# Slice attention in one phase, one-hots transposed two tiles sooner, a finer wait in the maxima, the experts' bias on VectorE, the result stored by the last projection

## The chip, the core and the metric

The kernel runs on one core of a Trainium2 chip. The metric is the device time of one execution in microseconds (us), the median of several; lower is better. Each engine (PE is TensorE, DVE is VectorE, ACT is ScalarE, POOL is GpSimd, SP is SyncE, which here only issues transfers) has its own instruction queue, and they meet through semaphores.

## The reference

Four graph layers, each with a feed-forward layer behind it, on N = 3125 nodes of 256 features and 53,125 edges sorted by target node. All is float32. Five places matter here:

```
# layer 1 experts: top-2 of 8, per (token, expert)
h = gelu((LN(x)*ln_g + ln_b) @ W1 + b1);  y = h @ W2 + b2
# layer 2 GAT, 4 heads: attention score per edge, softmax over the edges of a target
seg_max = segment_max(att, dst);  exps = exp(att - seg_max[dst])
out = segment_sum(x_proj[src] * exps / denom[dst], dst) + bias
# layer 3 feed-forward ("slice attention", 8 heads of 64 slices)
fx = LN(x) @ W_fx + b_fx;  w = softmax_g((LN(x) @ W_x + b_x) @ W_slice / temp)
token = (w^T fx) / (sum_n w + 1e-5)
V = attention(token) @ W_out;  x = x + w @ V + b_out
```

## The kernel before

The program is a chain of phases (`Phase`); an all-engine barrier closes each, so that no phase overlaps the next. The nodes stand as T = 25 tiles of P = 125 rows; the edges as NT = 440 tiles of 128, in NG = 55 groups of B = 8. Within a phase the order of each engine is written out by hand.

- **Experts of layer 1** (`experts1`): 56 tiles of 128 rows. Per tile PE does the first layer (L1930), transposes (L1922, L1939), the second layer (L1948), and then one product of a row of ones with the expert's bias row (L1950) into the same sum `pO`; DVE copies `pO` to `ys` (L1999). The bias rows `b2s` are loaded to one partition at the phase's start, ahead of all else that waits for `s_row`.
- **Maxima of layer 2** (`gnn2_maxima`): POOL gathers a row per edge (L2183, 440 indirect transfers), SP loads one-hots and stores the gathered rows, ACT makes masks for heads 0 and 1 (L2203), and DVE updates the running maxima `large`: head 2, head 3 (two instructions, L2239), then heads 0 and 1 together (L2243). All three updates of a tile go to a block that depends on the data, so before its first one DVE waits until all three of the tile before have landed (`s_top`, 3k). Per group `scores` (L2227) adds what was gathered; it waits for the group's gathers.
- **Weighted sums of layer 2** (`gnn2_sum`): per group PE turns the one-hots of group g+2 in two halves (`turn`, L2389), DVE copies each half to `OT` (`turned`, L2434), PE spreads target scores with `OT` (`bring`, 16 instructions, 8 columns wide, L2398), DVE makes the scores (L2441 to L2445), ACT and DVE (`weigh`, L2451) weight the gathered rows, PE sums them by target (`sums`, L2410) and DVE adds each tile's sum to `acc` (`add`, L2462). PE does `bring(g+1)` at the head of group g; it needs both halves of `OT` of g+1. The halves are turned behind tiles 2 and 5 and copied behind adds 3 and 6.
- **Slice attention** (`ffn3`): two runs of `project` over all 25 tiles (weights WS into SW, then WF into FX; L596, L620, L668, L629, L686), `softmax3` over the whole of SW (five passes, L3118 to L3129), `ffn3_tokens` (L3147), the small `ffn3_attention`, a last `project` that adds into X (L676), and `store_result`, one transfer of X (3,125 KB, L3315).

## Time and profile before

| | |
|---|---|
| runs | 7283.85 us median of 3 (7265.26 to 7295.03) |
| profiled execution | 7269.87 us; span 7268.1 us |
| granted TensorE clock, mean over the span | 0.776 |

The span is the time from the first to the last instruction in the trace; the execution's own time is 1.8 us longer. A clock of 1.00 is TensorE's full speed (2.4 GHz), 0.50 its lower level (1.2 GHz). A matmul in float32 shows as two instructions. Since phases don't overlap, the time is the sum of the phases, and each is read by itself.

### The profile page before, as it was taken

To read this page: it belongs to the slowest core of one execution; us is meant where nothing else is said; L and a number is where in the kernel's file an instruction comes from. 1 tells how busy PE (TensorE), PEld (TensorE's weight loads), DVE (VectorE), ACT (ScalarE), POOL (GpSimd) and SP (SyncE) were. 2 spreads that over 40 slices of the span, in tenths; PEclk is the share of its full clock that TensorE was granted. 3 is DMA by queue.
4 is the path that set the end of the run, shared out by engine and by line. 5 is a ranking of instruction groups with operands and counts; after the bars stand their busy time and mean duration, and the time that the engine had idled before them with its cause. 6 is when DMAs were issued, how large, how long until landed. Compare 5 with 4: busy or idle time off the path is not lost. (4 is left out here: it accounts for less than half of the span.)

```text
span 7268.1 us, 76177 instructions
## 1 busy us (share of the span) xinstructions
PE 4210.3 (58%) x16520; PEld 2935.3 (40%) x16521; DVE 3779.6 (52%) x8642; ACT 2499.9 (34%) x7374; POOL 2934.6 (40%) x2794
## 2 busy tenths in 40 slices
PE   1001776285487678865995200188699956666366
PEld 1001444253354344443663100177577734444234
DVE  7222777303566666654212477777711247776752
ACT  1001555210344334432431366444333334443121
POOL 4777777102277557720113377400000018886000
PEclk8555666597799899976997555588799968888677
DMA  3104222121366545532001688555200015555000
GB/s 110 36 21 42 51 51 45 48 90 58 102 203 212 152 134 159 161 83 93 30 30 49 145 267 266 186 183 178 84 18 13 5 66 193 199 192 163 7 0 21
DMA packets 457319, 753.23 MB, mean 104 GB/s; under 512 B 249165, under 2 KB 323848, under 8 KB 428825
## 3 DMA queue, kind: packets, MB, share of 16 engines
q1 hardware_dynamic: 324251, 456.13, 19.3%
q0 software_dynamic: 132736, 293.55, 15.1%
q8 instruction: 101, 1.65, 0.1%
q14 instruction: 231, 1.89, 0.1%
HBM read 551.31 MB, written 197.96 MB: 103 GB/s over the span
## 5 line engine op out<-in xcount | busy, mean ns | idle before, releaser
L2815 POOL DMA_INDIRECT sum_G<-table,hdr x440 | 596.4, 1355 | 1449.9 <-POOLq L62 1316.1
L1190 POOL DMA_INDIRECT conv_G<-table,hdr x880 | 833.4, 947 | 515.9 <-POOLq L62 222.6
L1314 PE MATMUL conv_pS<-conv_G,conv_OH 128*125 128x256 f32 x1760 | 554.6, 419 | 261.8 <-issue 153.1
L1264 DVE TENSOR_TENSOR g_acc<-conv_pS,g_acc 125x256 f32 x880 | 372.7, 424 | 419.2 <-PE conv_pS L1314 414.9
L1217 ACT ACTIVATE conv_G<-conv_G,hdr 128x256 f32<-128x256 f32 x880 | 417.4, 503 | 418.3 <-DMA conv_G<-table,hdr 415.3
L823 POOL DMA_INDIRECT att_G<-table,hdr x440 | 475.4, 1080 | 144.7 <-issue 138.6
L2183 POOL DMA_INDIRECT max_G<-table,hdr x440 | 416.3, 946 | 232.1 <-issue 139.3
L499 POOL DMA_INDIRECT sorted_rows<-front_pay,front_sl x416 | 419.6, 1009 | 209.2 <-issue 126.5
L1314 PEld LDWEIGHTS conv_pS<-conv_G,conv_OH 128*125 128x125 f32 x1760 | 294.1, 194 | 517.9 <-issue 305.5
L1017 PE MATMUL att_pS<-att_Wt,att_OH 128*125 128x261 f32 x880 | 384.9, 596 | 158.2 <-DVE att_Wt L898 142.3
L2844 PE MATMUL sum_pS<-sum_M,sum_OH 128*125 128x256 f32 x880 | 310.3, 438 | 282.6 <-DVE g_acc L2893 261.1
L2829 ACT ACTIVATE sum_PQ<-sum_PQ,hdr 128x64 f32<-128x64 f32 x1320 | 321.1, 334 | 437.2 <-DVE sum_PQ L2874 437.2
L2214 PE MATMUL max_pS<-ident,max_large 128*125 128x128 f32 x100 | 17.6, 325 | 614.7 <-DVE max_large L2243 613.3
L620 PE MATMUL project_pT<-ident,project_xt 125*128 125x125 f32 x750 | 172.1, 327 | 344.2 <-DVE project_xt L662 176.8
L2203 ACT ACTIVATE max_msk<-max_OH,g_U 128x125 f32<-128x125 f32 x880 | 301.5, 391 | 198.1 <-DVE max_large L2243 169.6
L2239 DVE SCALAR_TENSOR_TENSOR max_large<-max_OH,g_U,max_large 128x125 f32 x880 | 277.4, 355 | 153.5 <-DVE max_large L2243 109.2
L1017 PEld LDWEIGHTS att_pS<-att_Wt,att_OH 128*125 128x125 f32 x880 | 234.5, 289 | 275.0 <-issue 171.0
L1000 PE MATMUL att_pT<-ident,att_gm 128*4 128x128 f32 x55 | 22.7, 413 | 536.7 <-DVE att_gm L866 536.7
L2844 PEld LDWEIGHTS sum_pS<-sum_M,sum_OH 128*125 128x125 f32 x880 | 176.1, 214 | 359.4 <-DVE g_acc L2893 265.2
L987 ACT ACTIVATE att_Wt<-att_M,att_Wt 128x64 f32<-128x64 f32 x1320 | 321.1, 334 | 0.1
L2686 DVE SCALAR_TENSOR_TENSOR X<-exp_pY,f_gates,X 125x256 f32 x200 | 96.8, 484 | 420.6 <-PE exp_pY L2583 359.9
L2846 PE MATMUL sum_pS<-sum_PQ,sum_OH 128*125 128x256 f32 x880 | 293.4, 418 | 0.0
(534 smaller groups left out, 9965.1 us busy)
## 6 DMA issues: line engine op xcount, KB each, us to landing
gathered<-max_G SPq DMA_DIRECT2D x55, 1040.0 KB, 7.1
sum_G<-gathered SPq DMA_DIRECT2D x55, 1040.0 KB, 4.9
paths<-conv_TP SPq DMA_DIRECT2D x55, 1024.0 KB, 4.6
sum_TW<-paths SPq DMA_DIRECT2D x55, 1024.0 KB
sum_OH<-onehots SPq DMA_DIRECT2D x110, 500.0 KB, 3.8
onehots<-conv_OH SPq DMA_DIRECT2D x55, 500.0 KB, 3.2
max_OH<-onehots SPq DMA_DIRECT2D x55, 500.0 KB, 4.3
exp_w<-in_L_ffn_w SPq DMA_DIRECT2D x16, 1024.0 KB
```

What stands on the lines that cost most here:

```text
L499: pool.indirect_dma_start(out=sorted_rows, out_offset=bass.IndirectOffsetOnAxis(ap=sls[j][0:lanes, t:t + 1], axis=0), in_=pays[j][0:lanes, ...
L823: pool.indirect_dma_start(out=G[g % 2][:, t * F0:(t + 1) * F0], out_offset=None, in_=table, in_offset=bass.IndirectOffsetOnAxis(ap=hdr[:, ...
L987: done = act.activation(w3[:, t, h * A0:h * A0 + HD], messages(g)[:, t, 0:HD], ACT.Copy, scale=w3[:, t, h * A0 + HD:(h + 1) * A0])
L1017: pe.matmul(pS[k % RP][0:P, 0:S0], OH[g % 2][:, t * P:(t + 1) * P], weighted(g)[:, t, :], start=True, stop=True).then_inc(s_mm, 1)
L1190: pool.indirect_dma_start(out=G[u][:], out_offset=None, in_=table, in_offset=bass.IndirectOffsetOnAxis(ap=hdr[:, k * HB + SRC:k * HB + SRC ...
L1217: act.activation(G[u][:], G[u][:], ACT.Copy, scale=hdr[:, k * HB + WGT:k * HB + WGT + 1]).then_inc(s_wg, 1)
L1264: v.tensor_tensor(a, pS[k % RP][0:P, 0:D], a, ALU.add).then_inc(s_acc, 1)
L1314: pe.matmul(pS[k % RP][0:P, 0:D], OH[g % 2][:, u * P:(u + 1) * P], G[u][:], start=True, stop=True).then_inc(s_mm, 1)
L2183: pool.indirect_dma_start(out=G[g % 3][:, t * R2:(t + 1) * R2], out_offset=None, in_=table, in_offset=bass.IndirectOffsetOnAxis(ap=hdr[:, ...
L2815: pool.indirect_dma_start(out=G[g % 3][:, t * GW:t * GW + D], out_offset=None, in_=table, in_offset=bass.IndirectOffsetOnAxis(ap=hdr[:, k ...
L2829: last = act.activation(rows(PQ, g, PW)[:, t, (a + 2) * C3:(a + 3) * C3], rows(PQ, g, PW)[:, t, 0:C3], ACT.Copy, scale=hdr[:, k * HB + SH ...
L2844: pe.matmul(pS[k % RP][0:P, 0:D], oh, rows(M, g, D)[:, t, :], start=True, stop=False)
```

## The change

Five edits. (1) The experts' bias rows are loaded to all 128 partitions (1,024 KB in place of 8 KB), the PE product with ones is gone, and DVE's copy of `pO` becomes an addition. (2) In the maxima the one wait ahead of a tile's updates becomes three: head 2 waits for head 2 of the tile before, head 3 for head 3, and only the update of heads 0 and 1 for all three. (3) In the weighted sums the halves are turned behind tiles 0 and 3 and copied behind adds 1 and 4. (4) Both projections of the slice attention, the softmax and the tokens become one phase, `ffn3_slices`, tile by tile; the feature bias is added at the end to the tokens, for which eight small broadcast loads take the place of one. (5) The last projection stores its own result, five tiles at a time, and the phase `store_result` is gone.

```diff
@@ -582,7 +582,7 @@
                             sp.dma_start(table.rearrange("(t p) f -> p t f", p=P)[:, ds(i * U, U), :],
-                                         out[:, ds(i * (U * F), U * F)].rearrange("p (t f) -> p t f", f=F)
+                                         (out if add_to is None else add_to)[:, ds(i * (U * F), U * F)].rearrange("p (t f) -> p t f", f=F)
                                          [:, :, a:a + table.shape[1]]).then_inc(s_also, 16)
@@ -1826,7 +1826,7 @@
-        b1s, b2s = ph.sb("b1", [128, NE * KF]), ph.sb("b2", [1, NE * D])
+        b1s, b2s = ph.sb("b1", [128, NE * KF]), ph.sb("b2", [128, NE * D])
@@ -1843,7 +1843,7 @@
-                sp.dma_start(b2s[:], b2.rearrange("e d -> (e d)").unsqueeze(0)).then_inc(s_row, 16)
+                sp.dma_start(b2s[:], b2.rearrange("e d -> (e d)").unsqueeze(0).to_broadcast([128, NE * D])).then_inc(s_row, 16)
@@ -1945,10 +1945,9 @@
                     for f in range(KF):
-                        pe.matmul(pO[u % 2][:, 0:D], hT[:, f * 128:(f + 1) * 128],
-                                  W2s[:, ds(e * (KF * D) + f * D, D)], start=(f == 0), stop=False)
-                    pe.matmul(pO[u % 2][:, 0:D], C["ones"][0:1, :], b2s[:, ds(e * D, D)], start=False,
-                              stop=True).then_inc(s_o, 1)
+                        last = pe.matmul(pO[u % 2][:, 0:D], hT[:, f * 128:(f + 1) * 128],
+                                         W2s[:, ds(e * (KF * D) + f * D, D)], start=(f == 0), stop=(f == KF - 1))
+                    last.then_inc(s_o, 1)
@@ -1992,11 +1991,11 @@
-                    v.tensor_copy(ys[u][:], pO[u % 2][:, 0:D]).then_inc(s_oc, 1)
+                    v.tensor_tensor(ys[u][:], pO[u % 2][:, 0:D], b2s[:, ds(e * D, D)], ALU.add).then_inc(s_oc, 1)
@@ -2232,13 +2231,15 @@
                     v.wait_ge(s_pen, k // B + 1)
-                    if k:
-                        v.wait_ge(s_top, 3 * k)
                     for h in range(HA, NH):
+                        if k:
+                            v.wait_ge(s_top, 3 * k - NH + h)
                         a = large[:, ds(b * MW + h * P, P)]
                         v.scalar_tensor_tensor(a, penalty(k), U[:, k * NH + h:k * NH + h + 1], a, ALU.add,
                                                ALU.max).then_inc(s_top, 1)
                     v.wait_ge(s_msk, k + 1)
+                    if k:
+                        v.wait_ge(s_top, 3 * k)
                     a = large[:, ds(b * MW, HA * P)]
@@ -2419,7 +2420,7 @@
                         sums(g, t)
-                        if t in (2, 5) and g + 2 < NG:
+                        if t in (0, 3) and g + 2 < NG:
                             turn(g + 2, t // 3)
@@ -2473,7 +2474,7 @@
                         add(g, t, blocks[t])
-                        if t in (3, 6) and g + 2 < NG:
+                        if t in (1, 4) and g + 2 < NG:
                             turned(g + 2, t // 4)
@@ -3102,64 +3103,151 @@
-def softmax3(nc, L, pairs):
...
+def ffn3_slices(nc, C, X, rstd, nbias, WS, bS, WF, bfb, SW, FX, tok):
+    RX = 2
+    LATE = 2
+    with Phase(nc, "slice3") as ph:
...
+        xt = ph.ring("xt", RX, [P, D])
+        xT = ph.ring("xT", RX, [128, KD * P])
...
+        pT, pL, pF, pS = ph.ps("pT"), ph.ps("pL", 2), ph.ps("pF"), ph.ps("pS", HP)
...
             @block.scalar
             def _(act):
+                def normal(t):
+                    if t >= RX:
+                        act.wait_ge(s_tr, t + 1 - RX)
+                    act.activation(xt[t % RX][:], X[:, t * D:(t + 1) * D], ACT.Identity, bias=nbias[:, t:t + 1],
+                                   scale=rstd[:, t:t + 1]).then_inc(s_norm, 1)
+                for t in range(RX):
+                    normal(t)
+                act.wait_ge(s_one, 1)
+                for t in range(T):
+                    act.wait_ge(s_mf, t + 1)
+                    act.activation(FX[:, t * FXW:(t + 1) * FXW].rearrange("p (h c) -> p h c", c=129)[:, :, 0:128],
+                                   pF[0][0:P, :].rearrange("p (h c) -> p h c", c=128), ACT.Copy).then_inc(s_fe, 1)
+                    if t + RX < T:
+                        normal(t + RX)
+                    act.wait_ge(s_v, t + 1)
+                    act.activation(SW[:, t * IN3:(t + 1) * IN3], SW[:, t * IN3:(t + 1) * IN3], ACT.Exp).then_inc(s_e, 1)
             @block.tensor
             def _(pe):
+                def turn(t):
+                    pe.wait_ge(s_norm, t + 1)
+                    if t:
+                        pe.wait_ge(s_ev, t)
+                    for c in range(KD):
+                        last = pe.transpose(pT[0][:, c * P:(c + 1) * P], xt[t % RX][:, c * 128:(c + 1) * 128],
+                                            C["ident"][0:P, 0:P])
+                    last.then_inc(s_tr, 1)
+                def logits(t):
+                    pe.wait_ge(s_ev, t + 1)
+                    if t == 1:
+                        pe.wait_ge(s_b, 2)
+                    if t >= 2:
+                        pe.wait_ge(s_lo, t - 1)
+                    for c in range(KD):
+                        last = pe.matmul(pL[t % 2][0:P, :], xT[t % RX][:, c * P:(c + 1) * P], WS[:, c * IN3:(c + 1) * IN3],
+                                         start=(c == 0), stop=(c == KD - 1))
+                    last.then_inc(s_ml, 1)
+                def features(t):
+                    if t:
+                        pe.wait_ge(s_fe, t)
+                    for c in range(KD):
+                        last = pe.matmul(pF[0][0:P, :], xT[t % RX][:, c * P:(c + 1) * P], WF[:, c * IN3:(c + 1) * IN3],
+                                         start=(c == 0), stop=(c == KD - 1))
+                    last.then_inc(s_mf, 1)
+                def tokens(t):
+                    pe.wait_ge(s_sw, t + 1)
+                    pe.wait_ge(s_fe, t + 1)
                     for p in range(HP):
                         a, b = t * IN3 + p * 128, t * FXW + p * 129
                         last = pe.matmul(pS[p][:, 0:129], SW[:, a:a + 128], FX[:, b:b + 129], start=(t == 0),
                                          stop=(t == T - 1))
+                    return last
...
+                turn(0)
+                for t in range(T):
+                    if t + 1 < T:
+                        turn(t + 1)
+                    logits(t)
+                    features(t)
+                    if t >= LATE:
+                        tokens(t - LATE)
+                for t in range(T - LATE, T):
+                    last = tokens(t)
                 last.then_inc(s_all, 1)
             @block.vector
             def _(v):
                 ch = Chain(v, s_ch)
                 v.memset(FX[:].rearrange("p (n c) -> p n c", c=129)[:, :, 128:129], 1.0).then_inc(s_one, 1)
...
+                def turned(t):
+                    v.wait_ge(s_tr, t + 1)
+                    if t >= RX:
+                        v.wait_ge(s_mf, t + 1 - RX)
+                    v.tensor_copy(xT[t % RX][:], pT[0][:, 0:KD * P]).then_inc(s_ev, 1)
+                def shifted(t):
+                    v.wait_ge(s_ml, t + 1)
+                    v.tensor_tensor(SW[:, t * IN3:(t + 1) * IN3], pL[t % 2][0:P, :], bias[:], ALU.add).then_inc(s_lo, 1)
+                    v.wait_ge(s_lo, t + 1)
+                    ch(v.tensor_reduce(m[t % 2][:], heads(t), AX, ALU.max))
+                    v.tensor_tensor(heads(t), heads(t), over(m[t % 2][:], sh), ALU.subtract).then_inc(s_v, 1)
+                def weights(t):
+                    v.wait_ge(s_e, t + 1)
+                    ch(v.tensor_reduce(r[t % 2][:], heads(t), AX, ALU.add))
+                    ch(v.reciprocal(r[t % 2][:], r[t % 2][:]))
+                    v.tensor_tensor(heads(t), heads(t), over(r[t % 2][:], sh), ALU.mult).then_inc(s_sw, 1)
+                turned(0)
+                for t in range(T):
+                    if t + 1 < T:
+                        turned(t + 1)
+                    if t:
+                        weights(t - 1)
+                    shifted(t)
+                weights(T - 1)
                 v.wait_ge(s_all, 1)
                 for p in range(HP):
+                    last = v.tensor_copy(nm[:, p:p + 1], pS[p][:, 128:129])
+                ch(last)
+                ch(v.tensor_scalar(rn[:], nm[:], 1e-5, None, ALU.add))
                 ch(v.reciprocal(rn[:], rn[:]))
+                ch(v.tensor_tensor(nm[:], nm[:], rn[:], ALU.mult))
+                for p in range(HP):
+                    last = v.tensor_scalar(add[:, p * G3:(p + 1) * G3], bfb[:, p * G3:(p + 1) * G3], nm[:, p:p + 1], None,
+                                           ALU.mult)
+                ch(last)
                 for p in range(HP):
                     for b in (0, 64):
+                        ch(v.scalar_tensor_tensor(tok[b:b + 64, p * G3:(p + 1) * G3], pS[p][b:b + 64, b:b + 64],
+                                                  rn[b:b + 64, p:p + 1], add[b:b + 64, p * G3:(p + 1) * G3], ALU.mult,
+                                                  ALU.add))
@@ -3289,32 +3377,20 @@
         with ExitStack() as s2:
             sc = lambda n, s: s2.enter_context(nc.sbuf_tensor(f"f3_{n}", s, F32))
             FX, WS, bS = sc("FX", [P, T * FXW]), sc("WS", [128, KD * IN3]), sc("bS", [1, IN3])
-            WF, bF, tok = sc("WF", [128, KD * IN3]), sc("bF", [1, IN3]), sc("tok", [128, HP * G3])
+            WF, bfb, tok = sc("WF", [128, KD * IN3]), sc("bfb", [128, HP * G3]), sc("tok", [128, HP * G3])
             load_many(nc, [(WF[:].rearrange("p (c f) -> p c f", c=KD), dr["W_fx"].rearrange("(c p) f -> p c f", p=128)),
-                           (bF[:], dr["b_fx"].unsqueeze(0)), (bo[:], dr["b_out"].unsqueeze(0))])
+                           (bo[:], dr["b_out"].unsqueeze(0))]
+                      + [(bfb[b * G3:(b + 1) * G3, p * G3:(p + 1) * G3],
+                          dr["b_fx"][(2 * p + b) * G3:(2 * p + b + 1) * G3].unsqueeze(0).to_broadcast([G3, G3]))
+                         for p in range(HP) for b in range(2)])
             ffn3_weights(nc, C, dr["W_xT"], dr["b_xT"], dr["W_slice"], dr["b_slice"], dr["temperature"], WS, bS)
-            project(nc, C, X, rstd, nbias, w=WS, F=IN3, brow=bS[:], out=SW)
-            project(nc, C, X, rstd, nbias, w=WF, F=IN3, brow=bF[:], out=FX, pieces=HP)
-            softmax3(nc, SW, (P, T * H3))
-            ffn3_tokens(nc, C, SW, FX, tok)
+            ffn3_slices(nc, C, X, rstd, nbias, WS, bS[:], WF, bfb, SW, FX, tok)
             ffn3_attention(nc, C, tok, dr["W_q"], dr["W_k"], dr["W_v"], dr["W_out"], V)
         plain(nc, rstd, nbias)
-        project(nc, C, SW, rstd, nbias, w=V, F=D, brow=bo[:], add_to=X, kd=HP)
+        project(nc, C, SW, rstd, nbias, w=V, F=D, brow=bo[:], add_to=X, kd=HP, store=[(out, 0)])
...
-        ffn3(nc, C, X, rstd, nbias, layer("L3_ffn_"))
-        store_result(nc, X, out)
+        ffn3(nc, C, X, rstd, nbias, layer("L3_ffn_"), out)
```

**Order of PE in the weighted sums.** PE's instructions of one group between two `bring`s, before: `sum_40_pS` are the sums, `sum_40_pT` the transposed one-hots of the group after next.

```order
L2398 MATMUL sum_40_pD<-g_sd,sum_40_OT 128x8
L2410 MATMUL sum_40_pS<-sum_40_Wt,sum_40_OH 125x260 x3
L2389 MATMUL sum_40_pT<-ident,sum_40_OH 125x128 x4
L2410 MATMUL sum_40_pS<-sum_40_Wt,sum_40_OH 125x260 x3
L2389 MATMUL sum_40_pT<-ident,sum_40_OH 125x128 x4
L2410 MATMUL sum_40_pS<-sum_40_Wt,sum_40_OH 125x260 x2
L124 TENSOR_LOAD blk_i
```

The same place after the change:

```order
L2399 MATMUL sum_40_pD<-g_sd,sum_40_OT 128x8
L2411 MATMUL sum_40_pS<-sum_40_Wt,sum_40_OH 125x260
L2390 MATMUL sum_40_pT<-ident,sum_40_OH 125x128 x4
L2411 MATMUL sum_40_pS<-sum_40_Wt,sum_40_OH 125x260 x3
L2390 MATMUL sum_40_pT<-ident,sum_40_OH 125x128 x4
L2411 MATMUL sum_40_pS<-sum_40_Wt,sum_40_OH 125x260 x4
L124 TENSOR_LOAD blk_i
```

Each block of transposes stands two tiles sooner; four sums, not two, lie between the second block and the next `bring`.

**Order of DVE in the maxima.** Two tiles before the change. An ISA row sets a data-dependent address and holds the waits; semaphores are shown by the first name that their number had in the program: `front_2_ea` is `s_top` here, `front_2_ab` is `s_msk`.

```order
L2239 ISA [waits front_2_ea,front_2_tot,front_2_pref]
L2239 SCALAR_TENSOR_TENSOR max_38_large<-max_38_OH,g_U,max_38_large 128x125
L2239 ISA
L2239 SCALAR_TENSOR_TENSOR max_38_large<-max_38_OH,g_U,max_38_large 128x125
L2243 ISA [waits front_2_ab]
L2243 TENSOR_TENSOR max_38_large<-max_38_msk,max_38_large 128x250
```

After:

```order
L2238 ISA [waits front_2_ea,front_2_tot,front_2_pref]
L2238 SCALAR_TENSOR_TENSOR max_38_large<-max_38_OH,g_U,max_38_large 128x125
L2238 ISA [waits front_2_ea]
L2238 SCALAR_TENSOR_TENSOR max_38_large<-max_38_OH,g_U,max_38_large 128x125
L2244 ISA [waits front_2_ea,front_2_ab]
L2244 TENSOR_TENSOR max_38_large<-max_38_msk,max_38_large 128x250
```

No instruction moved; the last two address rows now wait for `s_top` too, and the value of the first is lower by two.

**Order of PE in the new slice phase**, one tile and the start of the next (before, these stand in three phases):

```order
L3155 MATMUL slice_65_pT<-ident,slice_65_xt 128x125 x2
L3166 MATMUL slice_65_pL<-f_WS,slice_65_xT 125x512 x2
L3174 MATMUL slice_65_pF<-f_WF,slice_65_xT 125x512 x2
L3183 MATMUL slice_65_pS<-f_FX,f_SW 128x129 x4
L3155 MATMUL slice_65_pT<-ident,slice_65_xt 128x125 x2
```

The transposes are those of tile t+1, the sums `slice_65_pS` those of tile t-2. On ACT one table load stands in the whole phase, ahead of the first exponential.

## Rows read from the trace of the kernel before

**Rows 1.** Windows of four stages: us, busy us of each engine, clock, DMA.

```profile
3399.00:3911.00 512.00, 498.48 (x2016) 325.62 (x2016) 98.26 (x225) 192.63 (x586) 52.94 (x56) 0.98 0.09 29
4068.00:4667.00 599.00, 0.00 (x0) 0.00 (x0) 439.33 (x1376) 347.89 (x935) 416.32 (x440) 0.50 0.82 245
4703.00:5198.00 495.00, 413.41 (x2200) 352.45 (x2200) 348.85 (x825) 228.62 (x935) 0.00 (x0) 0.88 0.52 175
6919.00:7124.00 205.00, 128.53 (x504) 72.55 (x504) 110.96 (x121) 40.76 (x52) 0.00 (x0) 0.81 0.00 0
```

**Rows 2.** Timeline of PE in the experts of layer 1: start, us, what.

```profile
3432.82 0.69 PE L1950 MATMUL exp_pO<-exp_b,ones 1*128 x2
3433.44 1.09 PE L1939 MATMUL exp_pG<-ident,exp_h 128*128 128x128 f32 x8
```

**Rows 3.** Timeline at the start of the experts' phase.

```profile
3400.37 0.28 SPq L1846 DMA_DIRECT2D exp_b<-in_L_ffn_b  x1
...
3402.79 0.48 ACT L1877 ACTIVATE exp_cur<-f_tokens 128x1 int32<-128x1 f32 x4 [57.11 <-DMA exp_lbs<-in_L_ffn_bT]
```

**Rows 4.** Timeline of DVE in the maxima.

```profile
4253.19 0.61 DVE L2239 SCALAR_TENSOR_TENSOR max_large<-max_OH,g_U,max_large 128x125 f32 x2 [0.26 <-DVE max_large L2243]
4253.71 0.41 DVE L2243 TENSOR_TENSOR max_large<-max_msk,max_large 128x250 f32 x1
```

**Rows 5.** The gathers of the maxima: duration min/median/max, first and last start.

```profile
L2183 POOL DMA_INDIRECT max_G<-table,hdr x440: 942/946/1209, 4068.8 to 4638.2; - x147
DMA to landing us min/median/max: 2.7/4.1/14.3
```

**Rows 6.** Timeline at the end of the maxima.

```profile
4638.16 0.95 POOL L2183 DMA_INDIRECT max_G<-table,hdr  x1 [0.30 <-issue]
...
4652.47 0.19 DVE L2227 TENSOR_TENSOR g_U<-max_G,g_eat 128x32 f32<-128x32 f32 x1 [2.08 <-DMA max_G<-table,hdr]
```

**Rows 7.** Timeline of DVE over one group of the weighted sums.

```profile
4838.85 1.22 DVE L2451 TENSOR_TENSOR sum_Wt<-sum_G,sum_Wt 128x1024 f32<-128x1024 f32 x1
4840.72 0.19 DVE L2441 TENSOR_TENSOR sum_x<-sum_pD,g_U 128x32 f32<-128x32 f32 x1 [0.66 <-PE sum_pD L2398]
...
4847.00 1.21 DVE L2451 TENSOR_TENSOR sum_Wt<-sum_G,sum_Wt 128x1024 f32<-128x1024 f32 x1
```

**Rows 8.** Weighted sums: PE's wait (us, times, longest), and one window.

```profile
PE sum_pD L2398 <- DVE sum_OT L2434: 76.0, 55, 2.1
...
4911.40:4914.40 3.00, 3.00 (x10) 2.52 (x9) 1.57 (x5) 2.97 (x13) 0.00 (x0) 0.50 0.76 319
```

**Rows 9.** Timeline of PE in the projection with WS.

```profile
6926.20 1.88 PE L629 MATMUL project_pO<-f_WS,project_xT 128*125 128x512 f32 x4
6927.91 0.38 PE L620 MATMUL project_pT<-ident,project_xt 125*128 125x125 f32 x2
6928.13 1.88 PE L629 MATMUL project_pO<-f_WS,project_xT 128*125 128x512 f32 x4
```

**Rows 10.** Groups of the slice attention, 6919 to 7124: busy us, mean ns.

```profile
L596 ACT ACTIVATE project_xt<-X,nbias,rstd 125x256 f32 x50 | 28.6, 596 | 93.0 <-PE project_pT L620 48.0 <-PEq L606 45.0
L3147 PE MATMUL tok_pS<-f_FX,f_SW 125*128 125x129 f32 x200 | 24.5, 288 | 69.2 <-DVE f_FX L3154 69.2
...
L668 DVE COPY project_xT<-project_pT 128x250 f32<-128x250 f32 x50 | 20.1, 408 | 0.4 <-DVE project_bias L653 0.4
...
L686 DVE TENSOR_TENSOR f_SW<-project_pO,project_bias 125x512 f32 (+1 forms) x25 | 17.3, 692 | 24.7 <-PE project_pO L629 24.7
...
L3118 DVE TENSOR_REDUCE soft_m<-f_SW 125x200 f32<-125x12800 f32 x1 | 13.5, 13486 | 0.8 <-PEq L62 0.8
...
L3129 ACT ACTIVATE f_SW<-f_SW 125x12800 f32<-125x12800 f32 x1 | 10.9, 10870 | 25.9 <-DVEq L3120 25.9
```

**Rows 11.** Timeline at the end of the program.

```profile
7238.19 0.42 DVE L676 TENSOR_TENSOR X<-X,project_pO 125x256 f32<-125x256 f32 x1 [2.12 <-PE project_pO L632]
7239.34 0.31 SPq L3315 DMA_DIRECT2D out_x<-X  x1
```

More of the change, by code:

```diff
@@ L3102, in _, with heads @@
                                    over(tr[0:1, :], [1, H3, G3]), ALU.mult))
-def softmax3(nc, L, pairs):
-    rows, runs = pairs
-    with Phase(nc, "soft3") as ph:
-        s_ch, s_v, s_e = ph.sem("ch"), ph.sem("v"), ph.sem("e")
-        m = ph.sb("m", [rows, runs])
-        l3 = L[:].rearrange("p (r g) -> p r g", g=G3)
-        sh = [rows, runs, G3]
-        with nc.Block() as block:
-            @block.vector
-            def _(v):
-                ch = Chain(v, s_ch)
-                ch(v.tensor_reduce(m[:], l3, AX, ALU.max))
-                ch(v.tensor_tensor(l3, l3, over(m[:], sh), ALU.subtract))
-                v.sem_inc(s_v, 1)
-                v.wait_ge(s_e, 1)
-                ch(v.tensor_reduce(m[:], l3, AX, ALU.add))
-                ch(v.reciprocal(m[:], m[:]))
-                ch(v.tensor_tensor(l3, l3, over(m[:], sh), ALU.mult))
+def ffn3_slices(nc, C, X, rstd, nbias, WS, bS, WF, bfb, SW, FX, tok):
+    RX = 2
+    LATE = 2
+    with Phase(nc, "slice3") as ph:
+        s_norm, s_tr, s_ev, s_b, s_ml, s_mf, s_lo, s_fe, s_v, s_e, s_sw, s_one, s_all, s_ch, s_m, s_d = (
+            ph.sem(n) for n in ("norm", "tr", "ev", "b", "ml", "mf", "lo", "fe", "v", "e", "sw", "one", "all", "ch", "m", "d"))
+        xt = ph.ring("xt", RX, [P, D])
+        xT = ph.ring("xT", RX, [128, KD * P])
+        bias = ph.sb("bias", [P, IN3])
+        m = ph.ring("m", 2, [P, H3])
+        r = ph.ring("r", 2, [P, H3])
+        nm, rn, add = ph.sb("nm", [128, HP]), ph.sb("rn", [128, HP]), ph.sb("add", [128, HP * G3])
+        pT, pL, pF, pS = ph.ps("pT"), ph.ps("pL", 2), ph.ps("pF"), ph.ps("pS", HP)
+        sh = [P, H3, G3]
+        def heads(t):
+            return SW[:, t * IN3:(t + 1) * IN3].rearrange("p (h g) -> p h g", g=G3)
+        with nc.Block() as block:
@@ L3126, in _ @@
             @block.scalar
             def _(act):
-                act.wait_ge(s_v, 1)
-                act.activation(L[:], L[:], ACT.Exp).then_inc(s_e, 1)
-def ffn3_tokens(nc, C, SW, FX, tok):
-    with Phase(nc, "tok3") as ph:
-        s_one, s_ch, s_all = ph.sem("one"), ph.sem("ch"), ph.sem("all")
-        rn = ph.sb("rn", [128, HP])
-        pS = ph.ps("pS", HP)
-        with nc.Block() as block:
+                def normal(t):
[3 more added lines that the diff above has]
+                                   scale=rstd[:, t:t + 1]).then_inc(s_norm, 1)
@@ L3140, in _ @@
             @block.tensor
             def _(pe):
-                pe.wait_ge(s_one, 1)
-                for t in range(T):
+                def turn(t):
[6 more added lines that the diff above has]
+                    last.then_inc(s_tr, 1)
@@ L3281, in _, with ffn3 @@
                     ch(v.tensor_copy(V[:, p * D:(p + 1) * D], pV[p][:, 0:D]))
-def ffn3(nc, C, X, rstd, nbias, dr):
+def ffn3(nc, C, X, rstd, nbias, dr, out):
     with ExitStack() as st:
```

20 lines of the change are left out of this document (6 added, 14 removed).

## The prediction

> **What bounds the kernel now.** I began with the stretches in which the edits lie, because phases don't overlap: what a phase gives back is given back in full. The windows [rows 1] show four different limits. In the experts PE is busy 498 of 512 us: PE sets the pace. In the maxima PE does nothing, DVE is busy 439 of 599 us and POOL 416, so neither is full and the reason must be read from the timeline. In the weighted sums PE is busy 413 of 495 us at a mean clock of 0.88. In the slice attention, 205 us, no engine is busy more than 129 us: work that could overlap stands in a row. Then I read the timeline of each.
>
> **Slice attention.** Before, it costs 205 us from 6919 to 7124 [rows 1]. After, PE's work for a tile is one pair of transposes, 0.22 us (6927.91 to 6928.13), two products of 512 columns, 1.71 us each (6926.20 to 6927.91), and the token sums, 24.5/25 = 0.98 us [rows 9, 10]: 4.62 us. DVE's is the copy of the turned tile 0.41, the addition 0.69, a reduction of 512 and a subtraction, a second reduction, a reciprocal and a product. The reduction of 12,800 took 13.49 us, 1.05 ns each; the addition at 0.69 for 512 says 0.15 fixed, so 0.69 each for all of them [rows 10]; with 0.2 for the reciprocal and some 0.15 of handoffs DVE needs 0.41 + 5 x 0.69 + 0.2 + 0.15 = 4.2 us. ACT's is the normalisation 0.60, a copy of 512 columns and an exponential of 512 (10.87/12,800 = 0.85 ns each, plus what a start costs, about 0.6 both), 1.8 us. So PE bounds, with one gap: `pF` is copied by ACT when the features' product ends, then ACT normalises tile t+2, and only then may PE turn it in order ahead of the next product. The chain is 0.60 + 0.57 + two handoffs of 0.06 = 1.29 us, of which PE's token sums cover 0.98. Period: 4.62 + 0.31 = 4.93 us. 25 of them are 123.3 us. I add 4 us at the start (bias product and the first tile at the low clock), 3 us at the end (the last exponential, weights and token sums, with nothing beside them), 5 us for 19 small DVE operations on the tokens, 1 us barrier: 136.5 us. The gain is 68.5 us. Loading takes eight small transfers in place of one, issued one behind the other at about 0.3 us each; most stand beside the landing of WF, I take 2.5 us. **Term: -66 us.** Bounds: PE alone without the gap, -74; DVE handoffs of 0.26 us as in the maxima [rows 4] at seven places, 4.2 + 1.6 = 5.8 us a tile, -44.
>
> **Result stored.** The transfer is issued at 7239.34 and the span ends at 7268.1: 28.8 us for 3,125 KB, with nothing beside it [rows 11]. After, four fifths are on their way while the projection still runs (5 tiles take about 14 us, a fifth needs 28.8/5 = 5.8 us). The last addition ends at 7238.61; issue, 5.8 us of data and about 1.5 us of fixed time give 7246.5. **Term: -21.5 us**, bounds -18 and -23.
>
> **Experts' bias.** PE's product with ones stands between 3432.82 and 3433.44, 0.62 us of PE's queue per tile [rows 2], and PE never waits there; 56 x 0.62 = 34.7 us. DVE's addition in place of the copy has the same length as its other additions and DVE is busy 98 of 512 us [rows 1]; the work that hides it is PE's next transposes and first layer, and were that cover gone it would cost 56 x 0.01 us. What it costs is the load: POOL's first gather hangs on ACT's first row, which waits for all four loads and begins at 3402.79, 2.4 us behind the issue of the bias [rows 3]. 1,024 KB at the pace of the final store (3,125 KB in 28.8 us) would be 9.4 us, 7 us later; below, nothing is later. The store writes rows to memory and this load writes rows of 8 KB to 128 partitions, which should be quicker; I take 4 us. **Term: -30.7 us**, bounds -27 and -35.
>
> **Maxima.** A tile takes DVE 0.52 us to the second kind of update, 0.41 us in it and 0.26 us of waiting for its landing [rows 4]: 1.19 us, five per cent under POOL's 1.25 us (0.946 and 0.30 between, [rows 5, 6]). The new values let the 0.26 us go: head 2 needs only head 2 of the tile before. But eight gathers last 10.0 us, and eight tiles of DVE with its other work hardly less; DVE at 0.94 us will then wait for the gathers at every `scores`. So the phase is not 440 x 0.26 = 114 us shorter. What is left is the end: the last gather is issued at 4638.16 and DVE's last `scores` starts at 4652.47, with 12 tiles still behind it [rows 6]. 12 x (1.20 - 0.94) = 3 us if the landing is as late again, and 12.5 us if it lands after the median 4.1 us [rows 5], at 4643.2. **Term: -6 us**, bounds 0 and -13.
>
> Here a rule of the Trainium skill speaks against the edit. The rows first: POOL's gathers lasted 942 to 946 ns throughout, 1209 at most, while DVE was busy 73% of the stage [rows 1, 5]. "SBUF — State Buffer", section "SBUF: two separate sides", says that DVE and GpSimd share a pair of ports by an exclusive lock, taken also by DVE operations with two inputs in SBUF against a GpSimd operation that reads it, as all three updates are. By the row the denser DVE costs POOL nothing; by the rule each gather could stand behind an update of 0.41 us. The trace does not agree so far: no gather shows such a wait.
>
> **Weighted sums.** In a group at full clock DVE goes from `weigh` at 4838.85 to the next at 4847.00, 8.15 us, and in it waits 0.66 us for PE's `bring` [rows 7]. `bring` had waited for the second half of `OT`, copied behind add 6: 76.0 us of PE over the phase, 1.4 a group [rows 8]. After, that half is copied behind add 4, `bring` runs while DVE does adds 5 to 7 and `weigh`, and the scores start at once. What is late next is the first sum, which waits for `weigh`; and the transposes behind tile 0 now delay the second sum by 0.44 us, of which 0.26 reach DVE. Net per full-clock group 0.61 - 0.26 = 0.35, to 7.8 us. 54 groups: **term -19 us**. The rest depends on the clock: the phase averages near (495 - 20)/54 = 8.8 us a group, not 8.15, since in part of the groups the clock falls to 0.50 for some 3 us [rows 8]. It fell after PE had idled 1 to 2 us and then run `bring`, whose matmuls are 8 columns wide. PE will now idle about 0.8 us behind `bring` (waiting for `weigh`) where it idled 1.4 before it: shorter, not gone. I expect it to fall nearly as often. Bounds: 0, if all that is won is lost to transposes in front, and (8.8 - 7.8) x 54 = -54 us if the clock stays up.
>
> **Sum.** 66 + 21.5 + 30.7 + 6 + 19 = 143 us. From the profiled execution, 7269.87 us: 7127. The median of the runs shown is 14 us above that execution; from it: **7141 us**.
>
> **Rivals.** (a) The clock in the weighted sums stays up: 35 us more, 7106. For it: PE's idle stretch is shorter; against: PE idle and `bring` together only shrink from 3.2 to 2.6 us. (b) The merged phase runs at 5.8 to 6 us a tile because DVE's handoffs are dear or ACT's order holds it up: 22 to 27 us less, 7165. For it: DVE at 4.2 is close below PE at 4.62. (c) The waits in both layer-2 phases only move: the maxima are paced by POOL, the first sum by `weigh`; 25 us less, 7166. (d) PE gets the low clock in the merged phase: 9.24 us a tile, 108 us less gained, 7249. Against: in the projections with the same products the rows run at the full pace [rows 9]. (e) The other side: denser updates in the maxima hold up POOL's gathers, which pace that phase. Each 0.01 us per gather costs 4.4 us; from 0.33 us a gather on (440 x 0.33 = 145) the change is no faster at all, and at 0.41, the length of one update, it is 7141 + 180 = 7321. This is the page's rule above, worked out from [rows 4, 5]; against it stand the even 946 ns.
>
> **How the numbers follow.** Chances: as forecast 0.66, (a) 0.10, (b) 0.10, (c) 0.07, (d) 0.04, (e) 0.03. By itself the forecast case spans 7115 to 7165 (its five bounds partly cancel). The range that leaves out (d), (e) and the far half of (a) is 7092 to 7185. What a measurement of this kernel can tell from no change is about 0.5%, 36 us: faster by more than that in all cases but (e) and half of (d), 0.93; within it 0.04; slower 0.03.
>
> **What would show it.** Right: a stage of about 137 us in place of the 205, with `slice_pF` and `slice_pL` matmuls 4.9 us apart; no L1950 row and experts' tiles of 8.1 us; DVE in the maxima waiting about 2 us per group for gathers, the gathers still 1.25 us apart; no wait of `sum_x` for `sum_pD`, mean clock in the sums still near 0.9; the last transfer issued within 0.5 us of the last addition and the span ending 8 us later. Wrong: a gather longer than 0.95 us; a clock of 0.50 in the merged phase; tiles there 5.5 us or more apart; a start of the experts more than 8 us later.

## The result and the profile after

The changed kernel takes 7196.0 us (median of 4 runs, 7152.4 to 7208.2) beside 7289.4 us for the kernel before in the same session: ratio 0.9867, 95% interval [0.9818, 0.9916]. So it is faster, by 93 us in the medians and by less than 2%, and the forecast (143 us less, 7141 us) was too good: the time lies 11 us above the range. The profiled execution took 7152.4 us, 117 us less than that of before.

Since phases don't overlap, I compared the first instruction of each phase in the two traces (us):

| stretch | before | after | difference | forecast |
|---|---|---|---|---|
| start to the experts' loads (unchanged) | 3400.0 | 3379.0 | -21.0 | 0 |
| experts | 514.7 | 473.2 | -41.5 | -30.7 |
| combination, projection (unchanged) | 154.1 | 156.6 | +2.5 | 0 |
| maxima, first to last gather | 569.4 | 621.3 | +51.9 | 0 |
| maxima, last gather to the next phase | 51.9 | 47.2 | -4.7 | -6 |
| own scores and weighted sums | 508.3 | 485.5 | -22.8 | -19 |
| to the weights of the slice attention (unchanged) | 1698.7 | 1705.7 | +7.0 | 0 |
| slice attention and store | 371.0 | 282.3 | -88.7 | -87.5 |

Four of five edits did what was forecast or more; the fifth, three finer waits in the maxima, made that phase 47 us longer instead of 6 shorter. The windows after, in the order of [rows 1]; columns as there. The maxima's window is the whole phase, 652 us where 599 had held nearly all of it.

```profile
3379.00:3852.00 473.00, 454.29 (x1904) 312.78 (x1904) 98.31 (x224) 192.66 (x586) 52.93 (x56) 0.98 0.11 34
4008.00:4660.00 652.00, 6.06 (x35) 6.06 (x36) 410.08 (x1387) 352.45 (x935) 468.53 (x440) 0.50 0.77 225
4690.00:5162.00 472.00, 412.43 (x2200) 349.05 (x2200) 344.25 (x825) 228.64 (x935) 0.00 (x0) 0.89 0.55 184
6890.00:7030.00 140.00, 123.08 (x452) 67.02 (x452) 102.42 (x198) 42.02 (x76) 0.00 (x0) 0.96 0.00 1
```

POOL is busy 468.5 us for the same 440 gathers (416.3 before), DVE less than before. Nobody does more work; the gathers themselves got longer. The gathers after, duration min/median/max in ns and first and last start, beside [rows 5]:

```profile
L2182 POOL DMA_INDIRECT max_G<-table,hdr x440: 942/948/1427, 4008.8 to 4630.1; - x147
```

and the group of the same line (busy us, mean ns), with DVE's wait for what was gathered (us, times, longest):

```profile
L2182 POOL DMA_INDIRECT max_G<-table,hdr x440 | 468.5, 1065 | 234.1 <-issue 152.6 <-POOLq L62 79.9 <-DMA gathered<-max_G 1.2
```

```profile
DVE g_U L2226 <- DMA max_G<-table,hdr: 160.7, 52, 8.1
```

The median is nearly unchanged (946 and 948 ns) and the mean rose from 946 to 1065 ns: some gathers are held, most are not. 440 x 0.119 = 52 us, all that the stretch grew by. DVE's updates did get denser, 0.85 us a tile, and all it won it now spends waiting for gathers. The timeline shows which are held; POOL first (start, us), then DVE in the same stretch:

```profile
4262.46 1.40 POOL L2182 DMA_INDIRECT max_G<-table,hdr  x1 [0.30 <-issue]
4264.16 0.95 POOL L2182 DMA_INDIRECT max_G<-table,hdr  x1 [0.30 <-issue]
...
4266.67 1.39 POOL L2182 DMA_INDIRECT max_G<-table,hdr  x1 [0.30 <-issue]
4268.37 0.95 POOL L2182 DMA_INDIRECT max_G<-table,hdr  x1 [0.30 <-issue]
```

```profile
4262.10 0.61 DVE L2238 SCALAR_TENSOR_TENSOR max_large<-max_OH,g_U,max_large 128x125 f32 x2
4262.62 0.42 DVE L2244 TENSOR_TENSOR max_large<-max_msk,max_large 128x250 f32 x1
4262.95 0.61 DVE L2238 SCALAR_TENSOR_TENSOR max_large<-max_OH,g_U,max_large 128x125 f32 x2
4263.47 0.42 DVE L2244 TENSOR_TENSOR max_large<-max_msk,max_large 128x250 f32 x1
...
4266.83 0.42 DVE L2244 TENSOR_TENSOR max_large<-max_msk,max_large 128x250 f32 x1
4267.15 0.61 DVE L2238 SCALAR_TENSOR_TENSOR max_large<-max_OH,g_U,max_large 128x125 f32 x2
4267.67 0.42 DVE L2244 TENSOR_TENSOR max_large<-max_msk,max_large 128x250 f32 x1
4271.16 0.19 DVE L2226 TENSOR_TENSOR g_U<-max_G,g_eat 128x32 f32<-128x32 f32 x1 [3.07 <-DMA max_G<-table,hdr]
```

The first held gather begins at 4262.46, inside the updates of heads 2 and 3. The update of heads 0 and 1, which begins before these have ended, ends at 4263.04, and the gather ends 0.82 us later, at 4263.86. The second ends at 4268.06, 0.81 us behind 4267.25. Of the phase's 188 gathers of over 1.0 us, 187 end 0.81 to 0.83 us behind the recorded end of a DVE instruction that reads two tensors of SBUF, 178 of them behind an update of heads 0 and 1. A gather that is not held lasts 0.95 us. So a held gather stands still near its own start (0.95 less 0.82 leaves 0.13 us) until that instruction has ended, and then needs 0.82 us more. Its end falls about 0.03 us before the end of the next tile's update too (4263.89), but only because DVE's tiles are 0.85 us apart.

The kernel before showed the same thing, in a phase that I had not read for it, with longer DVE instructions. Its gathers in the weighted sums of layer 3 (duration, first and last start), and one of them on POOL and on DVE:

```profile
L2815 POOL DMA_INDIRECT sum_G<-table,hdr x440: 941/949/2508, 5955.3 to 6684.4; - x147
```

```profile
6205.22 0.95 POOL L2815 DMA_INDIRECT sum_G<-table,hdr  x1 [0.31 <-issue]
6206.47 2.32 POOL L2815 DMA_INDIRECT sum_G<-table,hdr  x1 [0.30 <-issue]
6209.10 2.33 POOL L2815 DMA_INDIRECT sum_G<-table,hdr  x1 [0.30 <-issue]
```

```profile
6206.22 1.75 DVE L2882 TENSOR_TENSOR sum_M<-sum_G,sum_TW 128x1536 f32<-128x1536 f32 x1
6207.89 0.42 DVE L2893 TENSOR_TENSOR g_acc<-sum_pS,g_acc 125x256 f32 x1
6208.52 0.42 DVE L2893 TENSOR_TENSOR g_acc<-sum_pS,g_acc 125x256 f32 x1 [0.21 <-DVE g_acc L2893]
6208.86 1.75 DVE L2863 TENSOR_TENSOR sum_tmp<-sum_G,hdr 128x1536 f32<-128x1536 f32 x1
```

The first product ends at 6207.97 and the gather that began inside it at 6208.79; the second at 6210.61 and its gather at 6211.43: 0.82 us both times. All 215 gathers of over 1.0 us in this phase end 0.81 to 0.82 us behind the end of such an instruction.

### The profile page after: what moved, and what is told of

It is laid out like the page before. It is cut to its first block and busy times, and to the rows that moved or that the text cites. A ratio compares the mean times of both kernels' runs of the same rounds, so it can differ in the third digit from the quotient of the medians.

```text
span 7150.8 us, 75976 instructions
## 1 busy us (share of the span) xinstructions
PE 4147.2 (58%) x16356; PEld 2905.7 (41%) x16357; DVE 3729.2 (52%) x8717; ACT 2505.1 (35%) x7398; POOL 2977.4 (42%) x2794
## 5 line engine op out<-in xcount | busy, mean ns | idle before, releaser
L2182 POOL DMA_INDIRECT max_G<-table,hdr x440 | 468.5, 1065 | 234.1 <-issue 152.6
L620 PE MATMUL project_pT<-ident,project_xt 125*128 125x125 f32 x650 | 153.0, 334 | 343.7 <-DVE project_xt L662 176.6
```

Of the source, the lines that this page charges most:

```text
L2182: pool.indirect_dma_start(out=G[g % 3][:, t * R2:(t + 1) * R2], out_offset=None, in_=table, in_offset=bass.IndirectOffsetOnAxis(ap=hdr[:, ...
```

## Experiments

**Theory.** While an update of DVE that reads two tensors of SBUF runs, a gather of POOL that begins in it stands still until it has ended. **Rivals:** dense DVE work does it wherever its operands stand; or the transfers do; or the 47 us are variation from run to run. The stage figures below are from each kernel's trace.

**The edit taken out of the change, and put alone into the kernel before.** `e1` has the old wait in the changed kernel; `e2` is the reverse, the new waits in the kernel before:

```diff
+                    if k:
+                        v.wait_ge(s_top, 3 * k)
                     for h in range(HA, NH):
-                        if k:
-                            v.wait_ge(s_top, 3 * k - NH + h)
```

> The changed kernel with the edit of the maxima alone taken back (one wait for all three updates of the tile before). Theory: this edit costs some 47 us, since updates with no hole between them hold up POOL's gathers. Then gathers are back at 946 ns in the mean with none over 1.25 us, first to last gather of the maxima takes 569 us instead of 621, and the time is 47 us under the changed kernel's, about 7145 us, ratio to the kernel before 0.980. Rival: the 47 us are variation of that phase from run to run or come from the other edits (another layout of memory, other transfers ahead); then the stage stays near 620 us and the time near 7196.

> The kernel before with the edit of the maxima alone. Theory: slower than before by 47 us, some 7335 us, ratio 1.006 to 1.007; mean gather 1065 ns, first to last gather 621 us. Prediction's own step: 6 us faster, ratio 0.999, gathers 946 ns.

`e1`: 7142.4 us, ratio 0.9805 [0.9780, 0.9829]; first to last gather 569.3 us. `e2`: 7343.3 us, ratio 1.0083 [1.0053, 1.0112]; 621.0 us, and the phase's end 46.9 us where before had 51.9. Their gathers, `e1` first:

```profile
L2182 POOL DMA_INDIRECT max_G<-table,hdr x440: 942/946/1142, 4060.6 to 4629.9; - x147
```

```profile
L2183 POOL DMA_INDIRECT max_G<-table,hdr x440: 942/948/1433, 4090.6 to 4711.6; - x147
```

So the edit alone costs what the changed kernel lost, and variation is out: behind the experts' start the stages that an edit leaves alone repeat within 5 us (the 1.7 ms from the weighted sums to the slice attention within 11), this one within about 1, while the unchanged 3.4 ms ahead of the experts vary from 3379 to 3438 us between kernels. The interval of `e2` lies wholly above 1, where the forecast's step had put 0.999.

**The same density, other operands.** `e3`: the masks of heads 0 and 1 in PSUM. `e5`: the penalties of heads 2 and 3 in PSUM (ACT copies them there). `e4`: both. Waits and DVE's pace stay as in the changed kernel.

```diff
-        msk = ph.ring("msk", 4, [128, HA * P])
-        pS = ph.ps("pS", 4)
+        msk = pS = ph.ps("pS", 4)
+        pP = ph.ps("pP", 4)
...
+                    for j in range(2):
+                        last = act.activation(pP[(2 * g + j) % 4][:, 0:4 * P], OH[g % 3][:, j * 4 * P:(j + 1) * 4 * P], ACT.Copy)
...
-                        v.scalar_tensor_tensor(a, penalty(k), U[...
+                        v.scalar_tensor_tensor(a, pP[k // 4 % 4][:, k % 4 * P:(k % 4 + 1) * P], U[...
```

> The changed kernel, but the masks of heads 0 and 1 stand in PSUM, so that the update of heads 0 and 1 reads one tensor of SBUF and one of PSUM; the two updates of heads 2 and 3 read two tensors of SBUF as before. Theory (only updates with two tensors in SBUF hold a gather up): the stretch that holds is 0.5 us of each 0.85 us tile and ends before the next, so a gather waits less: mean 0.96 to 1.01 us, longest 1.3 us, first to last gather 575 to 600 us, time 20 to 45 us under the changed kernel's. Rival (any dense work of DVE holds gathers up, wherever its operands stand, or it is the transfers): mean stays 1.06 us, stage 620 us, time as the changed kernel's.

> The changed kernel, with the masks of heads 0 and 1 and the penalties of heads 2 and 3 in PSUM, so that none of the three updates reads two tensors of SBUF (the running maxima stay in SBUF). ACT has three more copies of 500 or 1,000 columns per group to make, DVE is as dense as in the changed kernel. Theory: every gather is back at 0.946 us, first to last gather 552 to 562 us (440 x 1.25 and little else), time 52 to 65 us under the changed kernel's, about 7135 us, ratio to before 0.978. Rival (dense DVE work as such): mean gather 1.06 us and 620 us.

> The changed kernel with only the penalties of heads 2 and 3 in PSUM; the update of heads 0 and 1 (0.41 us of each 0.85 us tile) reads two tensors of SBUF. Theory (every update with two tensors in SBUF holds a gather until its end): some gathers are still held, and they end with an update of heads 0 and 1; mean 0.96 to 1.01 us, first to last gather 575 to 600 us. Rival (only the pair with the per-partition scalar holds): mean 0.947 us, 569 us.

Gathers of `e3`, `e4`, `e5`:

```profile
L2181 POOL DMA_INDIRECT max_G<-table,hdr x440: 942/949/1142, 4025.9 to 4606.4; - x147
```

```profile
L2182 POOL DMA_INDIRECT max_G<-table,hdr x440: 942/947/960, 4050.9 to 4620.3; - x147
```

```profile
L2183 POOL DMA_INDIRECT max_G<-table,hdr x440: 942/946/1239, 4058.9 to 4639.4; - x147
```

Means 972, 947 and 972 ns; first to last gather 580.5, 569.4 and 580.5 us. With both operands moved no gather of 440 is longer than 0.96 us, though DVE runs the same instructions at the same density (0.85 us a tile). In `e3` all 74 gathers of over 1.0 us end 0.81 to 0.83 us behind the end of one of the two updates that still read SBUF twice; in `e5` 83 of 85 do so behind the update of heads 0 and 1. That decides for the theory against the other rivals. Times: `e3` 7129.8 us, 0.9810 [0.9783, 0.9838]; `e4` 7142.8 us, 0.9804 [0.9776, 0.9831]; `e5` 7163.0 us in one execution. The whole times cannot rank `e1`, `e3` and `e4`, whose intervals overlap; the stage can. I had expected 552 to 562 us for `e4`; it is 569.4, because POOL stands still once for 20.4 us near the start, in all kernels up to this one. `e4` does gain at the end most of the 6 us that the forecast gave the edit: 48.2 us behind the last gather, 52.7 in `e1`.

**Two other edits alone in the kernel before** (the diff is those two pieces of the change).

> The kernel before with two edits of the change alone, the experts' bias by VectorE and the one-hots turned two tiles sooner; they lie in different phases and are read by stage. If the edits act by themselves, the stretch from the experts' loads to the first gather of the maxima is 629 us as in the changed kernel (669 before), the weighted sums 485 us (504 to 508 before), the maxima 569 us from first to last gather. If those gains came from the neighbouring edits, 669 and 508. Time: 60 to 65 us under before by stages.

7251.0 us in one execution; experts to first gather 627.9 us, weighted sums 485.2 us, gathers 569.3 us. The edits act by themselves.

**One step further in two phases.**

```diff
                         bring(g + 1)
+                    if g + 2 < NG:
+                        turn(g + 2, 0)
                     for t in range(B):
                         sums(g, t)
-                        if t in (0, 3) and g + 2 < NG:
-                            turn(g + 2, t // 3)
+                        if t == 3 and g + 2 < NG:
+                            turn(g + 2, 1)
...
-    RX = 2
+    RX = 3
```

> The changed kernel with the maxima's edit taken back and two further edits. In the weighted sums the first half of the one-hots is turned ahead of the first sum, not behind it, in the 0.71 us in which TensorE waits for the weighting; in the slice attention three buffers in place of two, so that ACT normalises a tile sooner. Theory: the transposes (0.44 us) lie in a wait, the first adds are not delayed, 0.25 us a group at least and 14 to 25 us for the phase (485 to 460 to 471 us); the gap of 0.28 us in a tile of the slice attention goes, 7 us (137.5 to 130.5 us). Rival for the sums: the adds of DVE pace the group, then nothing is gained; rival for the slices: DVE at 5.0 us a tile paces it as well, then nothing.

7122.3 us in one execution. Weighted sums 459.7 us, 25 less, with PE waiting 0.18 us and not 0.71 for the weighting, and a granted clock of 0.92 against 0.89; slice attention 124.6 us, 12.9 less where I expected 7, its tiles 4.54 us apart and not 5.04.

**Does the hole or the step spare the gathers?** The step is the point of DVE's tile at which gathers begin (the phase, in the expectations). In the kernel before, DVE left a hole of 0.26 us in each tile, but 209 of its 385 gathers from 4100 to 4600 began in the 0.15 us behind the start of an update of head 2, and only 3 began 0.15 to 0.75 us behind it, where the changed kernel has nearly all of its held ones. `e9` moves the scores to change that step:

```diff
-                        if t == 4 and g + 1 < NG:
+                        if t == 2 and g + 1 < NG:
                             scores(g + 1)
```

> The changed kernel with the maxima's edit taken back, and DVE adds the scores of the next group behind tile 2, not behind tile 4. The updates keep the hole of 0.26 us in each tile. With the scores behind tile 4 POOL waited for them 0.3 us in 41 of 55 groups, so that POOL and DVE began each group at the same phase; with them sooner POOL waits for nothing. Theory A (the hole in each tile lets every gather through): mean gather 0.946 us, first to last 569 us as before. Theory B (it is the phase that spares the gathers, the hole alone does not suffice): some gathers are held, mean over 0.96 us, first to last gather over 575 us.

`e11` makes the hole small (the update of head 3 waits for `3 * k`):

> The changed kernel with one wait other: the update of head 3 waits for all three updates of the tile before, no longer for head 3 alone. Worked out from the tile of the changed kernel (0.52 us to the update of heads 0 and 1, next pair 0.33 us after it) and the landing 0.67 us after the start of that update, the hole shrinks to some 0.08 us a tile, with a tile of 0.93 us, so that DVE is not in step with POOL's 1.25 us. Theory A (any hole in which no update with two tensors of SBUF runs lets the waiting gather in): few gathers are held, the mean is under 0.98 us, and no gather is longer than 1.3 us. Theory B (only the length of the updates counts and the hole of 0.26 us was wide enough by luck of the phase): mean 1.03 to 1.06 us, longest about 1.4 us.

`e9`: mean 947 ns, 569.7 us, but the step stayed (205 of 361 gathers begin in the same 0.15 us, none from 0.15 to 0.75), so it decides nothing. `e11`: mean 1020 ns, longest 1.40 us, 601.6 us (7129.1 us in one execution); 298 of its 439 tiles still took DVE less than 0.87 us (312 in the changed kernel), so the edit made hardly a hole, and the result between A and B decides nothing either.

The traces answer the question all the same, gather by gather. In the ten traces of this phase in which updates read SBUF twice, 445 gathers began at least 0.10 us into such an update with 0.19 us or more of it left. All 445 lasted over 1.0 us. Of 2,276 that began while no such update had over 0.13 us left, 4 did. The kernel before, `e1`, `e6` and `e9` have none of the 445. Where one of their gathers met an update, it had begun ahead of it, less than 0.10 us into it, or with less than 0.19 us of it left, and 4 of their 1,760 lasted over 1.0 us. This one in the kernel before goes on unhindered beside the update that starts 0.09 us behind it, at 4253.19 [rows 4]:

```profile
4253.10 0.95 POOL L2183 DMA_INDIRECT max_G<-table,hdr  x1 [0.30 <-issue]
```

And a hole does not save one that begins too late. In `e7` this gather began 0.14 us into an update with a hole of 0.26 us behind it, and ended 0.81 us after that update:

```profile
4115.55 0.42 DVE L2242 TENSOR_TENSOR max_large<-max_msk,max_large 128x250 f32 x1
4115.69 1.09 POOL L2182 DMA_INDIRECT max_G<-table,hdr  x1 [0.31 <-issue]
4116.23 0.61 DVE L2238 SCALAR_TENSOR_TENSOR max_large<-max_OH,g_U,max_large 128x125 f32 x2 [0.26 <-DVE max_large L2242]
```

So it was the step that spared the gathers of the kernel before, Theory B of `e9`. A tile of 1.20 us keeps nearly in step with POOL's 1.25 us, one of 0.85 us doesn't. No run breaks the step and keeps the hole through the whole phase, so what that would cost is not shown.

**The best version.** The changed kernel with both operands in PSUM (`e4`), the two further edits of `e7`, and in the maxima only the first of eleven loads of scores ahead of the first one-hots (the others behind the stores of the first ten groups).

```diff
-                for q in range(NT // PIECE):
-                    a = q * PIECE
+                def scores_of(q):
...
+                    if g + 1 < NT // PIECE:
+                        scores_of(g + 1)
```

> All that the runs so far point to: the changed kernel with masks and penalties of the maxima in PSUM, the two edits of the run with the one-hots turned first and three buffers, and the loads of the targets' scores in the maxima spread over the first ten groups. Ahead of the first one-hots and the first store those eleven loads hold SP's queue for 39 us now, and POOL stands still once for 20.4 us. Theory: that 20 us goes (first to last gather 549 us, 440 x 1.25), the sums give 14 to 25, the slices 7; with the 52 and 4 of the maxima about 100 us under the changed kernel, 7095 to 7110 us, ratio to before 0.974 to 0.977. Rival: the spread loads only move the stall to a later group (each takes SP 3.5 us), first to last gather 569 us, ratio 0.979.

7090.1 us, ratio 0.970 [0.9666, 0.9735]; gathers 549.3 us from first to last: the 20 us are gone, and the time is 5 us better than the 7095 to 7110 us that I had expected. Then the same cure in layer 3, for the two products shown above:

```diff
+                    act.activation(pW[g % 2][:].rearrange("p (t c) -> p t c", c=C3), rows(TW, g, 4 * C3)[:, :, 3 * C3:4 * C3],
+                                   ACT.Copy).then_inc(s_w, 1)
...
-                                    w[:, :, 3 * C3:4 * C3].unsqueeze(2)
+                                    pW[g % 2][:].rearrange("p (t c) -> p t c", c=C3).unsqueeze(2)
```

> The best version so far, with the same cure in a phase that the change does not touch: in the weighted sums of layer 3 the gathers last 1.36 us in the mean, two of each eight 2.32 us, beside two DVE products of 1.75 us with both tensors in SBUF. Here the second tensor of these two products stands in PSUM (two more copies by ACT for each group). Theory: the gathers beside these products last 0.95 us again; POOL's group goes from 13.25 to 10.5 us, DVE's own work (9.3 us and 1.4 us of waits) is then as long, so 11 to 12 us a group: the stretch from its first to its last gather goes from 729 us to 600 to 660 us, mean gather about 1.05 us, and the time from 7090 to 6960 to 7025 us. Rival (the gathers wait in that phase for something else, transfers for instance): 729 us and 7090 us.

6949.2 us, ratio 0.9527 [0.9493, 0.9561], 11 us under the range that I had expected. Its gathers, and one such product with the gathers beside it:

```profile
L2828 POOL DMA_INDIRECT sum_G<-table,hdr x440: 942/946/1970, 5836.6 to 6441.1; - x147
```

```profile
6214.31 1.75 DVE L2914 TENSOR_TENSOR sum_M<-sum_G,sum_pW 128x1536 f32<-128x1536 f32 x1
```

```profile
6214.56 0.94 POOL L2828 DMA_INDIRECT sum_G<-table,hdr  x1 [0.30 <-issue]
6215.80 0.95 POOL L2828 DMA_INDIRECT sum_G<-table,hdr  x1 [0.30 <-issue]
```

The product lasts 1.75 us as before, the gather beside it 0.94 where it had lasted 2.32; mean 1072 for 1355 ns, and the stretch 604.5 us for 729. Of its gathers 101 are still held, 99 of them until the end of L2898 or L2905, two instructions that still read two tensors of SBUF; moving those too is untried.

## Why the prediction was wrong, step by step

**Maxima, -6: wrong, +47.** The step that failed is "By the row the denser DVE costs POOL nothing". The row gave the length of a gather beside updates with a hole in each tile and in step with POOL; I took it for a property of the gather, and gave the rival (e) 0.03. Its mechanism is what happened, at 0.12 us a gather (946 to 1065 ns), less than a third of an update, since only some gathers meet one. The end of the phase, which I had reckoned at -6, gave -4.7. 143 less 53 leaves 90 us, measured 93, and that closeness is partly luck: in the profiled executions the five edited stages gave back 106 us, with nearly 15 us from the experts and sums that I had not forecast, and the unchanged stages differ by another 11.

The rule of the Trainium skill that I had set against the edit ("SBUF — State Buffer", section "SBUF: two separate sides") says that a DVE operation with two inputs in SBUF and a GpSimd operation that reads SBUF shut each other out, and that whichever starts first keeps the other waiting for its whole length. The runs agree: none held of 440 with one input in PSUM, longest 0.96 us (`e4`), nearly every held gather begun inside such an update and going on only when one had ended, and 4 held of 2,276 begun outside one. I had said that the trace did not agree; it did, in its rows of L2815.

**Slice attention, -66: right, -67.** Tiles were 5.04 us apart (4.93 forecast), PE waited 0.28 us for ACT's normalisation (0.31), the phase's body took 137.5 us (136.5), at a clock of 0.96. PE after:

```profile
7002.10 1.88 PE L3166 MATMUL slice_pL<-f_WS,slice_xT 128*125 128x512 f32 x4
7003.82 1.88 PE L3174 MATMUL slice_pF<-f_WF,slice_xT 128*125 128x512 f32 x4
7005.54 1.06 PE L3183 MATMUL slice_pS<-f_FX,f_SW 125*128 125x129 f32 x8
7006.87 0.43 PE L3155 MATMUL slice_pT<-ident,slice_xt 125*128 125x125 f32 x2 [0.28 <-ACT slice_xt L3133]
```

**Result stored, -21.5: right, -21.6.** From the last addition's start to the end of the span 29.9 us before [rows 11], 8.3 now (7142.53 to 7150.8):

```profile
7142.53 0.42 DVE L676 TENSOR_TENSOR X<-X,project_pO 125x256 f32<-125x256 f32 x1 [2.12 <-PE project_pO L632]
7143.15 0.27 SPq L584 DMA_DIRECT2D out_x<-X  x1
```

**Experts' bias, -30.7: the right mechanism, too small; -41.5 lies outside my bounds of -27 and -35.** A tile went from 8.77 to 7.99 us, 0.78 and not 0.62. I had counted the product alone, but its neighbours became shorter too, the second layer from 3.55 to 3.45 us and the transposes from 0.93 to 0.88. PE, one tile before, then one after:

```profile
3606.07 3.62 PE L1948 MATMUL exp_pO<-f_W,exp_hT 128*128 x16
3609.62 0.69 PE L1950 MATMUL exp_pO<-exp_b,ones 1*128 x2
3610.24 1.09 PE L1939 MATMUL exp_pG<-ident,exp_h 128*128 128x128 f32 x8
3611.17 3.60 PE L1930 MATMUL exp_pH<-f_W,exp_yT 128*128 x8
```

```profile
3604.15 3.62 PE L1948 MATMUL exp_pO<-f_W,exp_hT 128*128 x16
3607.60 1.04 PE L1939 MATMUL exp_pG<-ident,exp_h 128*128 128x128 f32 x8
3608.48 3.60 PE L1930 MATMUL exp_pH<-f_W,exp_yT 128*128 x8
```

56 x 0.78 = 43.7 us; the load cost 2.6 us (ACT's first row 5.1 us behind its issue, 2.4 before), not 4.

**Weighted sums, -19: right, -23.** DVE's wait for `bring` went from 41.3 us over the phase to 6.4, PE's for the one-hots from 76.0 to 15.7, and the new wait is the foretold one, for `weigh`:

```profile
PE sum_pS L2411 <- DVE sum_Wt L2452: 41.7, 54, 2.9
...
PE sum_pD L2399 <- DVE sum_OT L2435: 15.7, 31, 0.9
...
DVE sum_x L2442 <- PE sum_pD L2399: 6.4, 2, 3.8
```

The clock stayed near 0.9 (0.89), as in the likeliest case.

## What to carry to other kernels

Before you make DVE denser in a phase that POOL's gathers pace, ask where the operands of DVE's instructions stand: one of two in PSUM lets the gathers through at the same DVE time. Ask also at what point of DVE's tile the gathers begin, since a change of pace moves it. A duration read in one phase holds for what stood beside it there; look up the same instruction in every other phase of the trace, and at its mean and maximum, not the median, before you call it fixed. When two events seem to coincide, check it where the period is another: the ends of the gathers met the ends of updates only by the length of a tile. And read several traces of a kernel by stages: here most repeat within 5 us, while the whole moves by 50.

## What the hardware showed that I had not expected

A gather needs DVE's instruction out of the way only near its own start. Over the 13 traces and both phases 3,403 gathers last more than 1.0 us, and 3,396 of them end 0.81 to 0.83 us behind the end of a DVE instruction with two tensors of SBUF, whether that one lasts 0.4 us or 1.75. So a gather waits for an instruction's end and is not slowed in proportion. If the next such instruction begins before the first has ended, it can wait for both, as at 4262.46. Who is held goes by who began first: see the 445 above.

An instruction with one of its two tensors in PSUM holds none. In `e10` 206 gathers began at least 0.10 us into one of the two products moved, with 0.19 us or more of it left, and the longest took 0.96 us. The price of the same contention in the phase that nobody had touched was larger than in the one that the change made worse: 125 us of 729 came back by moving two operands, against 52 us lost.
